# Expert matmuls in halves of 64 rows, with the maxima matmuls in pairs between them

**Trace summary.** One profiled execution on the slowest core, in us unless ns is written; L12 is line 12 of the kernel. 1 busy time (PEld: TensorE's weight loads), 2 busy tenths in 40 slices (PEclk: granted clock), 3 DMA queues, 4 the chain that ended last, 5 costly groups with the idle time before them and its releaser, 6 DMA issues.

```text
span 900.4 us, 14132 instructions; the slowest of 8 cores (893.6 to 900.4 us)
## 1 busy us (share of the span) xinstructions
PE 848.0 (94%) x5332; PEld 417.4 (46%) x5332; DVE 739.7 (82%) x1182; ACT 654.7 (73%) x1279; POOL 136.0 (15%) x114
## 2 busy tenths in 40 slices
PE   2999797999999899999999999999999999999998
PEld 2998565666666533333333333333333333333334
DVE  4776677898898899989999999999999999992802
ACT  3865332333322589979898898899899889889995
POOL 8141443554543200000000000000000000000000
PEclk9999998999999899999999999999999999999999
DMA  7677996110000002132050140213024001000001
GB/s 193 192 242 214 117 154 108 36 35 2 1 1 1 1 1 36 24 43 37 1 65 15 23 57 10 37 24 41 2 36 66 1 2 13 1 2 7 7 1 47
DMA packets 27068, 42.63 MB, mean 47 GB/s; under 512 B 6484, under 2 KB 18900, under 8 KB 25712
## 3 DMA queue, kind: packets, MB, share of 16 engines
q1 hardware_dynamic: 27000, 41.73, 24.5%
HBM read 27.54 MB, written 11.57 MB: 43 GB/s over the span
## 4 chain that ended last, share of the span: by engine, by line
PE 33%; DVE 30%; ACT 1%; issue 1%; DMA 1%; SPq 0%; DVEq 0%; ACTq 0%
DVE mx L1161 29%; PE pv L1067 16%; PE ring L1050 9%; PE ring L1042 7%; ACT pr L1149 1%; DMA qr<-q_parts_d 1%; PE ring L1093 0%; SPq L78 0%; SPq L85 0%; DVE base L1219 0%; ACT L1149 0%; DVE aT L1215 0%; ACT aT L1154 0%; PE ring L1117 0%; DVE quotient L1208 0%
## 5 line engine op out<-in xcount | busy, mean ns | idle before, releaser
L1149 ACT ACTIVATE pr<-ring 128x512 f32<-128x512 f32 x1024 | 525.6, 695 | 56.1 <-PE ring L1050 55.5
L1161 DVE TENSOR_REDUCE mx<-ring 128x1 f32<-128x512 f32 x768 | 478.8, 684 | 33.5 <-PE ring L1042 33.1
L1050 PE MATMUL ring<-qr,kr 64*128 64x512 f32 x1024 | 330.9, 439 | 1.9 <-PEq L213 1.4
L1042 PE MATMUL ring<-kr,qr 62*128 62x512 f32 x768 | 270.0, 442 | 10.8 <-DMA qr<-q_parts_d 2.0
L1067 PE MATMUL pv<-pr,v 128*32 128x512 f32 x2048 | 274.7, 608 | 1.5 <-ACT oT L1136 1.5
L1050 PEld LDWEIGHTS ring<-qr,kr 64*128 64x128 f32 x1024 | 163.2, 186 | 149.8 <-ACT pr L1149 129.0
L1042 PEld LDWEIGHTS ring<-kr,qr 62*128 62x128 f32 x768 | 125.7, 186 | 147.2 <-ACT pr L1149 90.0
L837 DVE TENSOR_REDUCE mx<-token_banks 128x2 f32<-128x1024 f32 x128 | 148.8, 1219 | 22.2 <-PE token_banks L448 22.2
L71 PE MATMUL token_banks<-xT,experts 128*128 128x512 f32 x384 | 102.5, 410 | 0.7 <-issue 0.7
L71 PEld LDWEIGHTS token_banks<-xT,experts 128*128 128x128 f32 x384 | 69.4, 190 | 26.2 <-issue 13.3
L1067 PEld LDWEIGHTS pv<-pr,v 128*32 128x32 f32 x2048 | 40.7, 109 | 78.3 <-ACT pr L1149 37.5
(11 more groups left out here) (112 smaller groups left out, 353.1 us busy)
## 6 DMA issues: line engine op xcount, KB each, us to landing
k_parts_d<-part SPq DMA_DIRECT2D x16, 512.0 KB, 4.2
kr<-k_parts_d SPq DMA_DIRECT2D x60, 128.0 KB, 4.7
kr<-k_parts_d SPq DMA_DIRECT2D x18, 256.0 KB, 11.8
x_place<-in_x SPq DMA_DIRECT2D x8, 512.0 KB, 6.1
qr<-q_parts_d SPq DMA_DIRECT2D x48, 64.0 KB, 6.1
raw<-in_L_ffn_Wg SPq DMA_DIRECT2D x8, 256.0 KB, 8.9
raw<-in_L_ffn_Wu SPq DMA_DIRECT2D x8, 256.0 KB, 7.9
raw<-in_L_ffn_Wd SPq DMA_DIRECT2D x8, 256.0 KB, 7.8
```

What stands on the lines that cost most here:

```text
L1042: nc.tensor.matmul(bank_of("m", n), c.qr[to % SLOTS][r0:r0 + TOP, t * P:(t + 1) * P], c.kr[to % SLOTS][r0:r0 + TOP, b * GT:(b + 1) * GT], ...
L1050: nc.tensor.matmul(bank_of("s", x), c.kr[s % SLOTS][r0:r0 + GROUP, k0:k0 + P], c.qr[s % SLOTS][r0:r0 + GROUP, j * GT:(j + 1) * GT], start= ...
L1149: nc.scalar.activation(pr[:, x % PROBS, :], bank_of("s", x), ACT.Exp).then_inc(st_read, 1)
L1161: nc.vector.reduce_max(c.mx[to % 2][:, grp, t, b:b + 1], bank_of("m", n), AX.X).then_inc(sc_read, 1)
```

**Starting point.**

- median of 3 runs: 901.51 us (897.8 to 923.86)
- profiled execution: 902.15 us
- its span (slowest core): 900.4 us
- TensorE matmul busy: 848.0 us, 94%
- VectorE busy: 739.7 us, 82%
- ScalarE busy: 654.7 us, 73%
- GpSimd busy: 136.0 us, 15%

**Task.**

```python
xn = _layernorm(x)
# attention
q = (xn @ Wq.T + bq).reshape(b, s, HEADS, HEAD_DIM) * SCALE      # k, v alike
scores = jnp.einsum('bqhd,bkhd->bhqk', q, k)
out = jnp.einsum('bhqk,bkhd->bqhd', softmax(scores), v) @ Wo.T + bo
# experts, every token through every expert
gate = jnp.einsum('btd,edi->beti', xn, Wg)
up = jnp.einsum('btd,edi->beti', xn, Wu)
e_out = jnp.einsum('beti,eid->betd', silu(gate) * up, Wd)
ffn = jnp.einsum('bte,betd->btd', weights, e_out)
x = x + out + ffn
```

**Change tried.** Each expert matmul of 128 rows becomes two of 64 rows. TensorE issues the lower half (rows 0 to 63) of each term of a product alternately with the upper half (rows 64 to 127) of a term of the product before it; the last upper half of a product falls at the start of the phase after next. Quads become pairs of maxima matmuls, up to two in a phase (one in its middle, one behind it). The maxima of phases 0 to 2 come ahead of the first multiply on VectorE, and the routing weights move from step 0 to step 1. The high and low parts of expert weights from the fourth expert on are prepared one step earlier. The last expert's second half is added at the start of the attention phase, whose PSUM ring now shares one tensor with the token phase. At the start, the six small loads move from SyncE's queue to ScalarE's, a square root on ScalarE loads its table ahead, and ScalarE instead of VectorE makes two of the small high parts.

```diff
-QUADS = OT * BANKS // 2
+PAIRS = OT * BANKS
...
+def down_bank(c, i, hf):
+
+    first = (PLACES * (i + 1) + 2 * KC + hf) % EBANKS * GT
+    return c.psum[:, first:first + GT].rearrange("p (t d) -> p t d", d=D)
...
+def add_last_expert(nc, c, dve, hf):
+
+    e, g = divmod(STEPS - 1, OWN)
+    dve.wait_ge(c.down_full, (STEPS - 1) * 2 + hf + 1)
+    for j in range(2):
...
-            load_rows(nc, c, 1)
             for m in range(3 * ERING, 3 * (ERING + 2)):
                 load_raw(m)
+            load_rows(nc, c, 1)
...
                     if kind == "v":
-                        pe.wait_ge(consts, 5)
+                        if is_own(g):
+                            pe.wait_ge(consts, 3)
...
+            terms = [(k, a, b) for k in range(KC) for a, b in ((0, 0), (0, 1), (1, 0))]
+            leads = [0]
+
+            def gate_up(i, half, w):
+                e, g = divmod(i, OWN)
+                out = (gate, up)[w](i, half)
+
+                def matmul(n, h):
+                    k, a, b = terms[n]
+                    rows = slice(h * GROUP, (h + 1) * GROUP)
+                    return nc.tensor.matmul(out, experts[a][rows, e % ERING, w, k, half * P:(half + 1) * P], xT[(FIRST_OWN + g) % 2][b][rows, k, :],
+                                            start=(h == 0 and n == 0), stop=(h == 1 and n == len(terms) - 1), skip_group_check=True)
+                return matmul
+
+            def down_proj(i, hf):
+                out = down(i, hf)
+
+                def matmuls(n, h):
+                    k, a, b = terms[n]
+                    rows = slice(h * GROUP, (h + 1) * GROUP)
+                    for j in range(2):
+                        c0 = (2 * hf + j) * P
+                        last = nc.tensor.matmul(out[:, j, :], hid[i % 2][a][rows, k, c0:c0 + P], experts[b][rows, i // OWN % ERING, 2, k, :],
+                                                start=(h == 0 and n == 0 and j == 0), stop=(h == 1 and n == len(terms) - 1), skip_group_check=True)
+                    return last
+                return matmuls
...
+                if n >= 2:
+
+                    pe.wait_ge(pair_read, n - 1)
+                for grp in range(2):
+                    r0 = GROUP * grp
+                    last = nc.tensor.matmul(pair_banks(n)[:, grp * GT:(grp + 1) * GT], c.qr[s][r0:r0 + TOP, t * P:(t + 1) * P],
+                                            c.kr[s][r0:r0 + TOP, b * GT:(b + 1) * GT], start=True, stop=True)
+                last.then_inc(pair_full, 1)
+
+            def both_halves(i, phase, lead, trail=None, behind=None):
+
+                last = len(terms) - 1
+                for n in range(len(terms)):
+                    if lead:
+                        ins = lead(n, 0)
+                        if n == last:
+                            ins.then_inc(lead_done, 1)
+                    if n == 0:
+                        done = behind and behind(last, 1)
+                    elif trail:
+                        if n == 1:
+                            pe.wait_ge(lead_done, leads[0])
+                        trail(n - 1, 1)
+                    if n == len(terms) // 2 - 1:
+                        pair = pair_at(i, 2 * phase)
+                        if pair is not None:
+                            score_pair(pair)
+                leads[0] += bool(lead)
+                return done
...
-                gate_up(i, 0, 1)
-                quad_after(i, 1)
+                if i < 2:
+                    both_halves(i, 1, u0, g0)
+                else:
+                    both_halves(i, 1, u0, g0, down_proj(i - 2, 1)).then_inc(down_full, 1)
+                pair_after(i, 1)
...
             act.wait_ge(consts, 1)
+            nc.scalar.activation(root_table[:, :], eps[:, :], ACT.Sqrt)
+            load_small()
...
-            dve.wait_ge(small_loaded, 6 * DMA)
-            nc.vector.tensor_copy(wT[0][0][:, :, D:VR], wr[:, :, :]).then_inc(consts, 1)
...
             for i in range(STEPS):
-                quad_maxima(i, 0)
+                for phase in (0, 1, 2):
+                    pair_maxima(i, phase)
                 multiply(i, 0)
-                for place in (1, 2):
-                    quad_maxima(i, place)
+                if i == 1:
+                    route_weights()
+                    assert links[0] == ROUTE_LINKS
+                for phase in (3, 4):
+                    pair_maxima(i, phase)
                 multiply(i, 1)
```

More of the change, by code:

```diff
@@ L209 @@
 EBANKS = 4
+def down_bank(c, i, hf):
[5 more added lines that the diff above has]
+    for j in range(2):
+        t = g * TPG + 2 * hf + j
+        last = nc.vector.scalar_tensor_tensor(out=c.base[:, t, :], in0=down_bank(c, STEPS - 1, hf)[:, j, :], scalar=c.wts[:, t, e:e + 1],
+                                              in1=c.base[:, t, :], op0=ALU.mult, op1=ALU.add)
+    return last
 def token_phase(nc, a, c):
@@ L233, in token_phase @@
         bo = sb("bo", [P, D], F32)
-        rtemp, eps = (sb(n, [P, 1], F32) for n in ("rtemp", "eps"))
+        rtemp, eps, root_table = (sb(n, [P, 1], F32) for n in ("rtemp", "eps", "root_table"))
         ones = sb("ones", [P, 2 * S // P], F32)
@@ L244, in token_phase @@
         before = sb("before", [P, E, E], F32)
-        wts = sb("wts", [P, OT, E], F32)
-        psum = pb("token_banks", [P, UBANKS * GT], F32)
+        wts, psum = c.wts, c.psum
         def bank(i, n=1):
@@ L257, in down, with pair_banks @@
         def down(i, hf):
-            return bank((PLACES * (i + 1) + 2 * KC + hf) % EBANKS).rearrange("p (t d) -> p t d", d=D)
-        def quad_banks(i):
-            return bank(EBANKS + 2 * i, 2)
+            return down_bank(c, i, hf)
+        def pair_banks(n):
+            return bank(EBANKS + 2 * (n % 2), 2)
         x_loaded = [sem(f"x_loaded{i}") for i in range(XRING)]
@@ L278, in token_phase @@
         hh_ready, hl_ready = sem("hid_high_ready"), sem("hid_low_ready")
-        down_full, down_used, added = sem("down_full"), sem("down_used"), sem("scaled_added")
-        bank_full, bank_read = sem("score_bank_full"), sem("score_bank_read")
+        down_full, down_used, added = c.down_full, sem("down_used"), sem("scaled_added")
+        lead_done = sem("lower_halves_of_products_done")
+        pair_full, pair_read = sem("score_pair_full"), sem("score_pair_read")
         chain = sem("norm_chain")
@@ L300, in pieces, with pair_at @@
             return [[v[:, k, c0:c0 + cols if cols else None] for v in pair] for k in range(KC)]
[L302 to L306, removed]
+        def pair_at(step, place):
+            n, total, pairs = (step - FIRST_STEP) * 2 * PLACES + place, (STEPS - FIRST_STEP) * 2 * PLACES, EARLY_SUPERS * PAIRS
+            if 0 <= n < total and (n + 1) * pairs // total > n * pairs // total:
+                return n * pairs // total
             return None
@@ L329, in _ @@
             load_weight(1)
[L330 to L335, removed]
             load_x(2)
@@ L429, in _, with score_pair @@
                 last.then_inc(unit_full, 1)
[L431 to L437, removed]
+            terms = [(k, a, b) for k in range(KC) for a, b in ((0, 0), (0, 1), (1, 0))]
[18 more added lines that the diff above has]
+                                                start=(h == 0 and n == 0 and j == 0), stop=(h == 1 and n == len(terms) - 1), skip_group_check=True)
+                    return last
+                return matmuls
+            def score_pair(n):
+                s, idx = divmod(n, PAIRS)
+                t, b = divmod(idx, BANKS)
                 if idx == 0:
@@ L466, in _, with pair_after @@
+            def pair_after(i, phase):
+                pair = pair_at(i, 2 * phase + 1)
+                if pair is not None:
+                    score_pair(pair)
             wait_free(pe, BY_ACT[-1])
@@ L468, in _ @@
             for i in range(STEPS):
+                g0, u0, g1, u1 = (gate_up(i, half, w) for half in range(2) for w in range(2))
+                if i:
+                    d0, d1 = (down_proj(i - 1, hf) for hf in range(2))
                 if i % OWN == 0:
@@ L473, in _ @@
                     pe.wait_ge(silu_done, 2 * i)
-                gate_up(i, 0, 0)
-                quad_after(i, 0)
+                if i < 2:
+                    both_halves(i, 0, g0)
+                else:
+                    both_halves(i, 0, g0, down_proj(i - 2, 1), down_proj(i - 2, 0)).then_inc(down_full, 1)
+                pair_after(i, 0)
                 if i:
                     pe.wait_ge(hid_ready, 2 * i)
-                gate_up(i, 0, 1)
-                quad_after(i, 1)
+                if i < 2:
+                    both_halves(i, 1, u0, g0)
+                else:
+                    both_halves(i, 1, u0, g0, down_proj(i - 2, 1)).then_inc(down_full, 1)
+                pair_after(i, 1)
                 if i == 1:
@@ L485, in _ @@
                     pe.wait_ge(down_used, 2 * (i - 2) + 1)
-                gate_up(i, 1, 0)
-                quad_after(i, 2)
```

(95 more changed lines are left out.)

5 lines of the change are left out of this document (1 added, 4 removed).

**Predicted.** With TensorE's row changes gone, VectorE's unchanged reductions and multiplies were taken to bound the expert steps. Expert stretch 10 + hole 2 + start 2, or 14 us off 901.5, gave about 888 us, range 878 to 900 us.

**Outcome.** Change in run time: -2.9%.

The changed kernel took 877.09 us (median of 4 runs, 875.99 to 879.83) against 904.32 us for the kernel before in the same comparison. The ratio is 0.9713, with a 95% interval of 0.9675 to 0.9751: 2.9% faster; the medians lie 24 us apart.

A forecast was written before the change was run, and what follows sets the result against it.

The forecast's parts named there:

- What bounds the expert steps: Expert steps: about 0.18 us per change back to 128-row matmuls vanishes, TensorE gains slack, and VectorE's reductions and multiplies set the step.
- The cost of a mode change: TensorE around maxima: four hold it 0.68 us, two 0.43; about 0.18 us is the change back; products 0.265 us a matmul.
- How far VectorE's share rises: Expert stretch of some 165 us: VectorE from 88 to about 95%, 95 us become 88, gaining 9 to 11 us.
- The hole near 135 us: Beginning of the stretch where the change acts: the hole shrinks by perhaps 2 us, since the routing weights come later.
- The start: Kernel start: square root's 1.28 us table load leaves the path, VectorE's 5.5 us wait stops blocking first weights; 2 us.
- The attention phase: After the expert steps: the phase keeps its work, with no gain counted.
- The strongest counter-case: Twice the matmuls and weight loads make TensorE issue-bound, 16 steps lose about 1 us each: 915 us; slower by over 2%, 0.07.

**Why the prediction was right in direction and short in size.**

The prediction was 888 us, with 878 to 900 us; 877.09 us were measured. It reasoned in these steps.

**What bounds the expert steps.** It said that each return from the 62-row maxima matmuls to 128-row products holds TensorE for about 0.18 us, that with all matmuls in two row groups this vanishes, and that VectorE's reductions then set the pace. The first part held, and it is the larger part of the main cause: without changes of row mode TensorE can give VectorE its maxima two at a time, and only both together fill VectorE. When one 32-column matmul of 128 rows was put ahead of each of the 128 maxima pairs in the changed kernel, it took 915.3 us; with the same matmul in 64 rows it took 881.1 us. The difference, 34.2 us, is what a change into full rows and back costs 128 times, and larger than the whole gain of 24 us (877.1 against 901.5 us). That VectorE then sets the pace held only with the smaller doses, as the four kernels below show.

**The cost of a mode change** was priced at half. The prediction read the way back from the maxima, and folded the way in and the lost prefetch of weights into the 0.265 us a matmul of the products. The traces show 0.20 us on each side: the maxima pair takes 0.43 us among 128-row matmuls and 0.23 us among halves, and six matmuls of 256 columns behind it 0.91 us against 0.71 us.

**How far VectorE's share rises** is the step that failed in size. The prediction let it rise from 88% to 95% and stop there, for no reason that a row gave. From 190 to 240 us it rose to between 48.96 and 49.89 of 50 us on the eight cores, 98% to 99.8%. VectorE had 83.83 us of work in 95 us of the kernel before; at 95% that takes 88 us and at 99.8% 84: 11 us saved instead of 7, and over the expert stretch, taken as some 165 us, 19 us instead of 12 (of which the prediction counted 9 to 11). The stretch with maxima was also longer than that: it shrank by 20.7 us in all, from 195.4 to 174.8 us, where the prediction had 10 for it and 2 for the hole. Over the whole of it VectorE's share rose from 85% to 95% (medians of the cores); most of what is missing lies at its end, where VectorE has no maxima left and waits for GpSimd's last addition (4.8 us on core 0).

**What made that possible was not priced.** The prediction didn't speak of the size of the doses, that is, of how many maxima matmuls TensorE does at a time for VectorE to reduce, though the diff changes it. With half rows but maxima four at a time the kernel took 894.4 us; with pairs but 128-row products 911.9 us; with both, 877.1 us; with neither, but the weights loaded early, 897.5 us. So, read against 897.5 us, halves alone bring about 3 us, pairs alone lose 14, and together they bring 20. The stretch with maxima alone says the same: 189.4, 206.5, 174.8 and 191.5 us in this order. Halves make a dose cheap enough to be given often, and often is what VectorE needs: with fours, TensorE waited 12.8 us for VectorE and VectorE 11.7 us for TensorE in 120 us; with pairs TensorE waited 3.9 us, and VectorE stood 0.3 us before its reductions (the same core of both kernels). One reservation: the kernel at 897.5 us also has the old start and the old order on VectorE, where the other three have the maxima of three phases ahead of the first multiply. The old order under the new schedule wasn't tried, so what part of the loss with fours belongs to the new order is open.

**The hole near 135 us** (VectorE busy 6.9 and TensorE 5.95 of 10 us in the kernel before) was given 2 us and laid to the routing weights. Its cause was another: the fourth expert's weights came behind the next key rows in the queue, ScalarE waited for them for 5.0 us, and VectorE's multiply waited 5.4 us behind it. Loading them earlier, and using them one step later, in the kernel before gave 4 us (ratio 0.9955, 0.994 to 0.997); the two were changed together. Putting the old order back in the changed kernel cost nothing certain (878.5 us).

**The start** was given 2 us, for the square root's table out of the path and VectorE's 5.5 us wait gone. The first expert matmul came 1.0 us earlier in the median of the cores. The square root's table load did leave the path (it ends at 2.1 us), but on the cores read the first tokens then arrived later: VectorE waited 6.6 us for them (core 4) where it had waited 3.9 us (core 2 of the kernel before). Why they did is open.

**The attention phase** was to keep its work, yet it was 2.3 us shorter, although the second half of the last expert's sum is now added inside it. No run here isolates this, but the traces show two things. The exponential's table load of 1.28 us now ends before the phase, and the first exponential starts 0.5 us after the first score matmul, where it started 1.1 us after it. And the clock differs. In the kernel before TensorE waited 1.37 to 1.41 us at the handover to this phase (0.47 to 0.73 us after the change, a gain that counts in the 20.7 us), and a few us later its granted clock fell on all eight cores to 0.50, the level of 1.2 GHz; in the changed kernel this came inside the phase's first 20 us on two cores only. In the first 12 us of the phase on core 4, before and after (length, busy us and count of the engines, granted clock, DMA):

```profile
301.20:313.20 12.00, 11.30 (x53) 5.66 (x53) 9.41 (x19) 9.72 (x19) 0.76 (x1) 0.72 0.01 3
```

```profile
274.20:286.20 12.00, 11.33 (x65) 4.97 (x67) 11.54 (x23) 10.24 (x20) 0.72 (x1) 1.00 0.02 3
```

By the traces' clock records TensorE was at the lower level for 11.2 us of the phase in the median core before and 2.6 us after, and in the changed kernel the core with 0.2 us of it took 594.1 us for the phase, the one with 6.8 us 597.2 us. So most of the 2.3 us may lie in the clock; that the change caused this, and would do so again, is not shown.

**The strongest counter-case**, that twice as many matmuls and weight loads make TensorE issue-bound (915 us), didn't come. A pair of halves starts every 0.23 to 0.24 us, no slower than one full matmul (0.235 us).

**What to carry to other kernels.**

Where matmuls of few rows stand between full ones, count the changes of row mode and price both sides of each from the start-to-start times of the trace. If they add up, cut the full matmuls into row groups as well, as accumulation into the same bank can be spread over two of them. Here the lower half of one product ran beside the upper half of the product before it, so that the two halves in flight were of different banks. Then look at the consumer: a cheap change lets the work for a saturated VectorE come in the smallest dose its buffers allow, and here the one brought little without the other (3 us of 20). When the next engine becomes the limit, take its plain busy time as the floor, unless a row shows a wait that will stay.

**What the runs showed of the hardware.**

A matmul of 128 rows and 32 columns between half-row matmuls costs 0.27 us more, net, than the same in 64 rows, which costs 0.03 us (881.1 against 877.1 us, 128 times). Twice as many weight loads were no burden: in the changed kernel they are busy 42.90 of 50 us and the products run at the pace of full ones. In the Trainium skill, "TensorE: Matmul & The Clock Gate", section "Part 3: Packing small matmuls — row/col tiling", weight loads overlap running matmuls only when their row groups differ. The traces do not bear out that condition: in the kernel before the first 48 expert matmuls of 128 rows started every 0.235 us, and their 48 weight loads, of 128 rows too, were busy 11.03 us in the same 11.26 us. So here loads overlap matmuls of the same rows as well, and the measurement decides.

Two cores of the changed kernel's profiled run had a granted clock of 0.81 to 0.83, between the two levels of 1.2 and 2.4 GHz, from about 25 to 187 us, while they stayed as busy as the others; the other two cores of their die had 0.97 and 0.98 from 20 to 190 us. This is core 2:

```profile
20.00:88.00 68.00, 65.83 (x377) 59.69 (x375) 44.01 (x116) 44.02 (x89) 17.75 (x18) 0.83 0.62 216
...
150.00:190.00 40.00, 40.00 (x396) 39.75 (x392) 38.94 (x39) 14.31 (x29) 21.17 (x17) 0.83 0.15 42
```

Their first expert matmul came at 88.1 and 85.6 us, against 79.3 to 81.3 us on the other six: that phase is TensorE's. From first expert matmul to attention they took 195.6 and 195.7 us, against 194.8 to 198.6 us: in the changed expert phase even this clock left VectorE at 38.94 of 40 us.
